# A four-layer graph network on eight cores: row-tiled attention scores, and plain fp32 products in place of most split ones

## What was changed

- Layer 1 scores: the DMA stacks are gone. q and k are plain fp32 on their natural rows, and each head's product contracts 32 partitions of its own row tile; two row tiles write two banks in turn.
- Plain fp32 products for layers 0, 1 and 3, the edge columns' product, the second attention of layer 2 and its feed-forward. The three fp32r products stay for layer 2's large ones (`gx`, `hT`, `wh3`).
- Leaky ReLU is one parametric-ReLU activation on ScalarE. Signs are turned: masks are +1e9, VectorE takes a minimum and the exponential has scale -1, so the step that negated the maximum is gone. Layer 2's first logits come from one small product with selection matrices (`SRC`, `DST`), in two halves.
- Loads are cut and ordered by need, over the queues of SyncE and ScalarE; the first layer's attention row is broadcast by a matmul; the second bias rows are added by matmuls.
- ScalarE copies half of the transposed probabilities (heads 1 and 3), and the heads' product of a pair is one stage.
- Each engine has its own order list. The last pair's end is done graph by graph.

```diff
-_COLS = [("W0", C * (D + 2)), ("Wq", C * D), ...
-ORDER = [x.split(".") for x in """
...
+ORDER = {engine: [x.split(".") for x in text.split()] for engine, text in {
+    "PE": """
...
-        def three(pe, dst, a, b, start, stop):
...
             def natural(g, bank, off, width, xt_, b, w):
                 for c in range(C):
-                    last = three(pe, g.bank(bank, slice(off, off + width)), part(xt_, ALL, c, node(b)), part(w, ALL, c, slice(0, width)),
-                                 c == 0, c == C - 1)
+                    made = T_.matmul(g.bank(bank, slice(off, off + width)), xT[:, c, node(b)], w[:, c, 0:width], start=begin and c == 0,
+                                     stop=end and c == C - 1)
...
-            def stack(name, order):
-                    for j, which in enumerate(order):
-                        for r in range(R):
-                            sp.dma_start(f(to[DH * j:DH * (j + 1), r]), f(src[which][DH * r:DH * (r + 1)])) \
-                              .then_inc(S[f"stack{g.i}"], 16)
...
             def scores(u):
-                    T_.matmul(g.bank(u % 2), ident_b[:], mask_r[:].rearrange("p r n -> p (r n)"), start=True, stop=False)
-                    for r in range(R):
-                        last = T_.matmul(g.bank(u % 2, slice(r * P, (r + 1) * P)), g.qs[:, r, t, node(b)], g.ks[:, r, t, node(b)],
-                                         start=False, stop=r == R - 1)
+                    for w in range(2):
+                        T_.matmul(g.bank(w), ident_b[:], mask_r[:].rearrange("p r n -> p (r n)"), start=True, stop=False)
+                    for t in range(C):
+                        for b in range(G):
+                            for w in range(2):
+                                r, j = 2 * u + w, 2 * t + b
+                                made = T_.matmul(g.bank(w, slice(j * P, (j + 1) * P)), g.qq[r * DH:(r + 1) * DH, t, node(b)],
+                                                 g.kk[r * DH:(r + 1) * DH, t, node(b)], start=False, stop=j == R - 1)
...
             def g2a(b):
-                    edges(g, b, part(g.e2, ALL, b, slice(0, H2)), part(g.e2, ALL, b, slice(H2, 2 * H2)), mask2_r[:]).then_inc(S["z2_ps"], 1)
+                    T_.matmul(g.bank(b), ident_b[:], mask2_r[:].rearrange("p h n -> p (h n)"), start=True, stop=False)
+                    T_.matmul(g.bank(b), g.ee[:, node(b)], SRC[:].rearrange("p h n -> p (h n)"), start=False, stop=False)
+                    for h in range(H2):
+                        made = T_.matmul(g.bank(b, slice(h * P, (h + 1) * P)), DST[:, h], g.ee[:, node(b)], start=False, stop=h == H2 - 1)
...
-            def leaky(g, n, z, m, small, b=""):
-                V.tensor_tensor(m, m, z, ALU.max).then_inc(S[n + "_l"], 1)
-                V.tensor_reduce(small(0), m, AX, ALU.max).then_inc(S[n + "_l"], 1)
-                V.tensor_scalar(small(1), small(0), -1.0, None, ALU.mult).then_inc(S[n + "_top"], 1)
+            def leaky(dst, src, slope, **kw):
+                return copy(dst, src, ACT.Prelu, scale=slope, alpha=1.0 / slope, **kw)
...
+            def least(n, m, small, count):
+                V.tensor_reduce(small(0), m, AX, ALU.min).then_inc(S[n + "_top"], 1)
...
+            def probsT(u):
+                def fn(g):
+                    act.wait_ge(S["p1_ps"], g.pe(f"p{u}"))
+                    copy(g.pT[u][:].rearrange("p j n -> p (j n)"), g.bank(1)).then_inc(S["p1b"], 1)
```

More of the change, by code:

```diff
@@ L24 @@
 H2 = 4
-MASK = -1.0e9
+MASK = 1.0e9
 EPS = 1e-5
 SLOPE0, SLOPE2 = 0.2, 0.01
-STACK = 16 * 2 * 3 * R
 SCALE = 1.0 / float(np.sqrt(DH))
[L32 to L42, removed]
@@ L71 @@
 RANK = {}
-for _stage, _pair in ORDER:
-    RANK[_stage, _pair] = sum(s.rstrip("0123456789") == _stage.rstrip("0123456789") for s, _ in RANK)
+for _engine, _list in ORDER.items():
+    for _stage, _pair in _list:
+        RANK[_engine, _stage, _pair] = sum(e == _engine and s.rstrip("0123456789") == _stage.rstrip("0123456789") for e, s, _ in RANK)
 _ROWS = ["bo", "b2", "gamma", "beta", "b3"]
@@ L135, in build @@
[L135 to L142, removed]
@@ L175, in build @@
+        adj_i = at(3, 9, "adj_i", [P, P], I32)
+        att0_row, ones_row = at(2, 12, "att0_row", [1, 2 * D]), at(2, 13, "ones_row", [1, P])
         class Pair:
             def __init__(g, i):
[L179 to L183, removed]
@@ L206, in __init__ @@
-                g.e0, g.e2, g.e3 = ((hi[:, i], lo[:, i]) for hi, lo in (e0, e2, e3))
+                flat, halves, half = [P, G, D], [P, C, G * P], [P, G, P]
+                g.xt, g.xn, g.wh = at(i, 0, "xt", halves), at(i, 1, "xn", flat), at(i, 2, "wh", [P, G, D + 2])
+                g.m0, g.p0, g.x1T = at(i, 4, "m0", half), at(i, 4.5, "p0", half), at(i, 5, "x1T", halves)
+                g.qq, g.kk, g.val, g.xr = at(i, 6, "qq", halves), at(i, 7, "kk", halves), at(i, 8, "val", flat), at(i, 9, "xr", flat)
@@ new lines, in __init__ @@
+                g.sm = at(i, 10, "sm_a", [P, R, P]), at(i, 11, "sm_b", [P, R, P])
+                g.pT = tuple(at(i, u, f"pT_{u}", [P, R, P]) for u in (12, 13, 2, 3))
+                g.oT, g.x2n = at(i, 0, "oT", halves), at(i, 14, "x2n", flat)
+                g.x2T, g.ee, g.xb = at(i, 5, "x2T", halves), at(i, 6, "ee", [P, G * P], F32R), g.x2n
+                g.m2, g.p2 = at(i, 2, "m2", [P, G, H2, P]), (at(i, 12, "p2_hi", [P, G, H2 * P], F32R), at(i, 10, "p2_lo", [P, G, H2 * P], F32R))
+                g.hT = at(i, 2, "hT_hi", [P, H2, C, G * P], F32R), at(i, 6, "hT_lo", [P, H2, C, G * P], F32R)
@@ new lines, in build @@
+        names = """att0_in attH_in W0_in Wqkv_in Wo_in bo_in adjt_in Wh_in Wout_in W3_in adj_in cols_in rows_in ident picks ones ones_row chain
+            masks adjt att0_ps att0 W0a W0_all Wouta_p Wout_hi Wout_lo Wa_z Wa_p Wh_hi Wh_lo Wa_ok Wouta_ok rows_ok brows bq_ok
+            xt_in0 xt_in1 xt_in2 xt_in3 xn_in0 xn_in1 xn_in2 xn_in3
+            wh_ps wh wc_ps wc z0_ps g0_m g0_top g0_p g0_s g0_r p0_ps p0 av0_ps
+            y0 n0_st n0_rs x1 x1T_ps x1T xr q_ps q k_ps k v_ps v
+            s_ps smin s_p s_rec s_pn p1_ps p1 p1b o_ps o wo_ps
+            y1 n1_st n1_rs x2 x2T_ps x2T x2_hi x2_lo xb er_ps er_h er
+            z2_ps g2_m g2_top g2_p g2_r g2_pn p2_ps p2 p2_lo g_ps g g1
+            h_ps h_n h_e h_f h_hi h_lo wh3_ps wh3
+            z3_ps g3_m g3_top g3_p g3_r p3_ps p3 av3_ps o3_e o3_e1 o3
+            oT_ps oT f1_ps hid f2_ps y2 n2_st n2_rs n2g y3
+            n3_st n3_rs x3 x3T_ps x3T mj_ps mi_ps x3m mj am_ps
+            y4 t_y t_st t_rs t_x n4_st n4_rs x4 out""".split()
@@ L340, in _ @@
-            sp.wait_ge(S["out"], 16 * NG)
+            load_t(turns[0])
+            load_t(turns[1])
+            load_n(turns[0])
+            load_t(turns[2])
+            sp.dma_start(wqkvo[:, 0:3].rearrange("p k c d -> p (k c d)"), weight("Wq", 3 * C * D)).then_inc(S["Wqkv_in"], 16)
+            load_t(turns[3])
+            load_n(turns[1])
+            sp.dma_start(rowsb[:, 0], rows[:, 0]).then_inc(S["bo_in"], 16)
+            load_n(turns[2])
+            load_n(turns[3])
+            sp.dma_start(Wo.rearrange("p c d -> p (c d)"), weight("Wo", C * D)).then_inc(S["Wo_in"], 16)
@@ new lines, in _, with ones @@
+            nc.gpsimd.memset(ones_f[:], 0.0).then_inc(S["ones"], 1)
+            nc.gpsimd.memset(first_p[:], -1.0).then_inc(S["ones"], 1)
+            def ones(tile, begun, first, pattern, done):
+                nc.gpsimd.affine_select(out=tile, in_=begun, compare_op=ALU.not_equal, fill=1.0, base=-first, pattern=pattern,
+                                        channel_multiplier=1).then_inc(S[done], 1)
+            pool.wait_ge(S["ident"], 3)
+            ones(ident[:], ident[:], 0, [[-1, P]], "ident")
@@ new lines, in xb, with deviation @@
+            def xb(g):
+                if g.first:
+                    pool.wait_ge(S["rows_in"], 16)
+                pool.wait_ge(S["x2T_ps"], g.all)
+                pool.wait_ge(S["x2_lo"], g.all)
+                nc.gpsimd.tensor_tensor(g.xb[:], g.x2n[:], row["beta"], ALU.add).then_inc(S["xb"], 1)
+            def deviation(k):
+                def fn(g):
+                    if g.last and k == 4:
+                        for b in range(G):
+                            pool.wait_ge(S["t_st"], 2 * b + 2)
+                            nc.gpsimd.tensor_tensor(g.ve[:, k, b:b + 1], g.mv[:, k, b, 1:2], eps_t[:, 0:1], ALU.add).then_inc(S["t_rs"], 1)
+                            pool.wait_ge(S["t_rs"], 2 * b + 1)
+                            nc.gpsimd.tensor_tensor(g.rs[:, k, b:b + 1], g.ve[:, k, b:b + 1], pow_t[:, 0:1], ALU.pow).then_inc(S["t_rs"], 1)
+                        return
+                    pool.wait_ge(S[f"n{k}_st"], g(2, 2))
+                    nc.gpsimd.tensor_tensor(g.ve[:, k], g.mv[:, k, :, 1], eps_t[:], ALU.add).then_inc(S[f"n{k}_rs"], 1)
+                    pool.wait_ge(S[f"n{k}_rs"], g(1, 2))
+                    nc.gpsimd.tensor_tensor(g.rs[:, k], g.ve[:, k], pow_t[:], ALU.pow).then_inc(S[f"n{k}_rs"], 1)
```

(157 more changed lines are left out.)

1104 lines of the change are left out of this document (484 added, 620 removed).

## The program it belongs to

```python
# layer 0: attention from two edge columns
Wh = x @ W;  e = (Wh @ a_src)[:, None] + (Wh @ a_dst)[None, :]
x = LN(x + softmax(mask(leaky(e, 0.2))) @ Wh)
# layer 1: multi-head attention, 8 heads of 32 features
q, k, v = h @ Wq.T + bq, h @ Wk.T + bk, h @ Wv.T + bv
x = LN(x + concat(softmax(mask(q_h @ k_h.T / sqrt(32))) @ v_h) @ Wo.T + bo)
# layer 2: 4 heads of 256 features, then one of 256 over the 1024; slope 0.01
h = elu(softmax(mask(leaky(f1_h + f2_h))) @ (x @ W_h))          # 4 heads
o = elu(softmax(mask(leaky(g1 + g2))) @ (h @ W_out))
y = relu(o @ w1 + b1) @ w2 + b2 + o
x = LN(x + LN(y) * gamma + beta)
# layer 3: message passing
x = LN(x + deg * (x @ Wi.T + b) + adj @ (x @ Wj.T))
```

## The kernel as it stood

| what | value |
|---|---|
| median of 3 runs (lowest, highest) | 281.87 us (280.99, 282.43) |
| span of the profiled execution, slowest core | 280.7 us |
| spans of the eight cores | 275.7 to 280.7 us |
| mean granted TensorE clock, median of die 0 / die 1 | 0.881 / 0.876 |
| TensorE busy | 208.9 us (74%), 1447 instructions |
| VectorE busy | 202.3 us (72%), 575 instructions |
| ScalarE busy | 145.1 us (52%), 434 instructions |
| GpSimd busy | 118.4 us (42%), 125 instructions |
| chain that ended last | PE 50%, DVE 27%, SyncE's queue 8%, ACT 5%, DMA 3%, issue 3%, POOL 2% |

### Profiler output for the unedited kernel

The page is one execution under the profiler, slowest core; times in us unless marked ns, Lnnn a source line. Parts: engine busy times, 40 slices in busy tenths (PEclk is TensorE's granted clock), DMA queues, the critical chain, the costliest instruction groups (busy, mean ns, idle before and its releaser), DMA issues.

```text
span 280.7 us, 4350 instructions; the slowest of 8 cores (275.7 to 280.7 us)
## 1 busy us (share of the span) xinstructions
PE 208.9 (74%) x1447; PEld 187.9 (67%) x1456; DVE 202.3 (72%) x575; ACT 145.1 (52%) x434; POOL 118.4 (42%) x125
## 2 busy tenths in 40 slices
PE   0066782751788649599869999999999996895870
PEld 0065682751577549487768799999999995773760
DVE  0755677899898724887877986366577468979975
ACT  1035333542648714657286899848798536431210
POOL 1142550823574502251764243932535741574412
PEclk9997597795879966986987999999999999799595
DMA  6999404434203343300000000000000000000013
GB/s 155 297 338 303 179 5 105 103 90 103 51 0 86 93 103 85 85 2 1 2 0 0 2 1 2 0 0 2 0 4 0 2 0 1 2 0 0 1 37 112
DMA packets 9254, 16.54 MB, mean 59 GB/s; under 512 B 2064, under 2 KB 4368, under 8 KB 8720
## 3 DMA queue, kind: packets, MB, share of 16 engines
q1 hardware_dynamic: 9232, 16.26, 20.4%
HBM read 8.92 MB, written 1.05 MB: 36 GB/s over the span
## 4 chain that ended last, share of the span: by engine, by line
PE 50%; DVE 27%; SPq 8%; ACT 5%; DMA 3%; issue 3%; POOL 2%; POOLq 0%; DVEq 0%; ACTq 0%
PE ps L231 13%; PE ps L233 12%; PE ps L232 12%; SPq L314 7%; DVE scrap L651 6%; DVE n_bn L751 3%; PE ps L1004 2%; PE ps L1092 2%; PE ps L1030 2%; DMA adjt_i<-in_adj_t 2%; DVE top L745 2%; PE ps L1103 2%; DMA ks<-kk_hi 1%; PE ps L1026 1%; DVE x2n L764 1%
## 5 line engine op out<-in xcount | busy, mean ns | idle before, releaser
L524 ACT ACTIVATE sm<-ps,s1neg 128x128 f32<-128x128 f32 x64 | 22.6, 369 | 18.6 <-DVE s1neg L817 16.6
L384 POOL TENSOR_TENSOR sm<-sm,s1rec 128x512 f32<-128x512 f32 x16 | 16.6, 1039 | 31.5 <-DVE s1rec L823 31.5
L410 POOL TENSOR_TENSOR hT_lo<-he,hT_hi 128x512 fp32r<-128x512 f32 x16 | 20.4, 1289 | 18.3 <-ACT hT_hi L577 18.3
L364 POOL TENSOR_TENSOR n_ve<-n_mv,eps_t 128x2 f32<-128x2 f32 x20 | 4.2, 210 | 40.7 <-DVE n_mv L756 40.7
L231 PE MATMUL ps<-w_lo,xT_hi 128*128 128x258 f32 x16 | 7.0, 437 | 16.6 <-DVEq L693 16.6
L891 DVE SCALAR_TENSOR_TENSOR he<-he,ps 128x512 f32<-128x512 f32 x16 | 10.9, 686 | 11.7 <-ACT he L458 11.6
L458 ACT ACTIVATE wh_hi<-ps 128x256 fp32r<-128x256 f32 (+1 forms) x20 | 8.5, 425 | 20.3 <-PE ps L233 15.5
L231 PE MATMUL ps<-hT_lo,w_hi 128*128 128x256 f32 x64 | 18.3, 286 | 0.0
L231 PE MATMUL ps<-w_lo,hT_hi 128*128 128x258 f32 x64 | 18.3, 286 | 0.0
L1092 PE MATMUL ps<-ks,qs 96*128 96x128 f32 x64 | 15.2, 378 | 4.1 <-DMA ks<-kk_hi 4.1
L233 PE MATMUL ps<-hT_hi,w_hi 128*128 128x256 f32 x64 | 18.0, 282 | 0.0
(11 more groups left out here) (230 smaller groups left out, 865.6 us busy)
## 6 DMA issues: line engine op xcount, KB each, us to landing
qs<-xT_hi SPq DMA_DIRECT2D x32, 64.0 KB, 2.0
ks<-kk_hi SPq DMA_DIRECT2D x32, 64.0 KB, 2.0
xt<-in_x_t SPq DMA_DIRECT2D x4, 256.0 KB, 11.0
xn<-in_x_n SPq DMA_DIRECT2D x4, 256.0 KB, 12.3
raw_Wqkvo<-in_weights SPq DMA_DIRECT2D x1, 1024.0 KB, 8.0
att_h<-in_att_rows SPq DMA_DIRECT2D x2, 512.0 KB, 11.1
raw_Wh<-in_weights SPq DMA_DIRECT2D x1, 1024.0 KB, 14.4
raw_Wout<-in_weights SPq DMA_DIRECT2D x1, 1024.0 KB, 18.2
```

What stands on the lines that cost most here:

```text
L384: nc.gpsimd.tensor_tensor(g.sm[:], g.sm[:], g.s1rec[:, u % 2].unsqueeze(2).to_broadcast([P, R, P]), ALU.mult).then_inc(S["s_pn"], 1)
L410: nc.gpsimd.tensor_tensor(g.hT[1][:, h], g.he[:, h % 2].rearrange("p (c n) -> p c n", c=C), f(g.hT[0][:, h]), ALU.subtract).then_inc(S["h_ ...
L524: last = nc.scalar.activation(g.sm[:, r], g.bank(u % 2, slice(r * P, (r + 1) * P)), ACT.Exp, bias=g.s1neg[:, u % 2, r:r + 1], scale=SCALE, ...
```

## Measured

The kernel now needs 25.1% less time.

The changed kernel took 211.26 us (median of 4 runs, 210.85 to 211.82), the kernel before 281.83 us beside it: a ratio of 0.7486, 95% interval 0.7458 to 0.7514. The span of the profiled execution fell from 280.7 to 209.6 us. In some executions the cores of one die take longer at a lower granted clock, so times are those of the others, and "one run" marks a kernel that has only one such.

The account below looks back on a forecast made before the run. It took latency and side work to bound the kernel to about 140 us, TensorE from 170 to 200, VectorE the end. Gains of 14 + 6 + 14 + 8 + 10 less 6 made 46, so 236 us, 8 times in 10 between 218 and 256.

Parts of the forecast that it names:

- the stacks: SyncE's stack issues and their landings leave the path: about 20 us, of which 14 us count as gain.
- the start: First matmuls no longer wait for split inputs and folded columns: 6 us gained in the first 20 us.
- VectorE's side work: Low halves, negation, leaky maximum, half the probability copies: 50 of VectorE's 202 us go, worth 14 us.
- the edge products: TensorE's 96 broadcast products for edges shrink to a third: about 8 us gained.
- the end: VectorE's stretch, busy 17.6 of 20 us, loses its low halves and their handoffs: 10 us gained.
- the price of plain products: At 0.45 us per 256-column product, some 176 products add 12 us of TensorE time, half on the path: plus 6.
- the stretch before 140 us: Up to about 140 us: latency and side work, TensorE busy 23.3 of 30 us between 80 and 110 us.
- The slower outcome: Plain products take 0.85 us at half clock and TensorE binds layers 0, 1 and 3: near 288 us, chance 0.06.

## Looking back

### Why the time fell by far more than predicted

**The main cause is the order of work on each engine, which the prediction left out of its sum.** It named, for 46 us, the stacks, the start, VectorE's side work, the edge products, the end, and the price of plain products; the separate lists for each engine had no term. With only those lists replaced by the old common one, and every instruction of the changed kernel kept, the kernel took 270.5 us (one run) against 211.3: 59.2 of the 70.6 us gained. (About 4 of them come from a granted clock of 0.81 near the end, on its slowest core and one other.) TensorE's work was then about the same (200.2 against 197.0 us), but it idled 49.3 us where the changed kernel idles 12.6, and lost 19.2 us to a low clock where the changed one, from 20 us on, loses none. The step that failed is the reading of the stretch before 140 us: TensorE was busy 23.3 of 30 us there at a clock of 0.78, and the prediction took this for latency that goes with the part that the chain names. It should have asked why a four-pair pipeline with other work ready was idle at all. Each engine takes its list in order, so in the common order a small result (a copy of 0.41 us) that stands behind 16 folding products on VectorE keeps TensorE idle for 7.55 us. This shows that the gain needs the new order with the new instructions. What the new order would give the old instructions wasn't measured, and it is one common list that was tried.

**The clock was a missing term, and a large one.** The kernel before lost 24.8 us to it (busy time times one less the granted clock, summed over the trace), the changed one nothing by the same sum. In the kernel with the common order the granted clock is 0.72, then 0.50 (1.2 GHz), where TensorE was busy 0.96 and 1.48 of 5 us, and 1.00 (2.4 GHz) again in the second of two stretches with 3.50 and 4.27 of 5. The start has it too, where no clock is recorded: in the changed kernel 256-column records are 0.427 us apart up to 19.2 us and 0.217 from 19.5 us on, an estimated loss of 7.4 us (2.6 in the kernel before, whose TensorE starts late). The Trainium skill, page "TensorE: Matmul & The Clock Gate", Part 1, says that the throttled state is the default and that activity releases it; the rows agree. Against the kernel before, then, 59.2 us less idle time came with about 20 us less lost to the clock. This is no fixed rate: with the stacks taken from the kernel before, the eight cores idled 60.6 to 65.2 us each and lost from 18.9 to 37.9.

**"Without the stacks 14 us are won": no gain, taken alone.** With the scores read as plain fp32 from 32 partitions and the stacks gone, the kernel before took 295 us against 282.5. Four of its cores stayed at 278.6 to 279.5 us, where the kernel before has 275.7 to 280.7; the slowest lost 13.1 us more to the clock. The chain had shown about 20 us of SyncE's issues, but not what they bought: four stacked products take 0.40 us at full clock, four plain ones 1.08. The row tiles, which the prediction didn't price, make this good: two tiles at work bring eight heads to 1.09 us, and without them the changed kernel took 220.6 us against 211.3. The Trainium skill, page "TensorEngine Tiling (Array Packing)", Gotcha 1, has different row tiles write to different PSUM banks, as this kernel's two banks in turn do; no run here tried one bank.

**"VectorE loses 50 us, worth 14": the amount low, the worth high.** VectorE's busy time fell by 68.6 us (202.3 to 133.7). Plain products alone on the kernel before took 27.8 us off it and gained 5.4 us (0.7 to 9.4 by the interval), though TensorE's work rose by 11.2 us at the same time. Together with the missing stacks the kernel took 289.7 us, slower than before. An engine's busy time is worth only what waits for it, and in the old order others waited anyway.

**"Plain products add 12 us to TensorE, half on the path": the size about held.** A plain product of 256 columns takes 0.433 us at full clock (allowed: 0.45), three split ones 0.35 (taken as 0.38), and with the plain products alone the work of the kernel before rose by 11.2 us. "Half on the path" wasn't measured by itself; in the changed kernel 9.3 us more, from score products without row tiles, is the full price of them, while 14.3 us less in layer 2 gave back 4.5, with ScalarE busy 17.98 of 20 us there and on 24% of the chain. The Trainium skill, page "FP8 and Floating Point Precision", TensorE Precision Notes, counts four passes for true fp32; the trace roughly agrees, with 0.433 us against 0.117 for one split product, a factor of 3.7.

**The slower outcome was added up wrong.** It had 80 us for plain products of 0.85 us at half clock, less 46, on 282: that is 316 us and not 300, and no row stands behind the overlap that brings it to 288. Its sign did show, for a while: up to 19.2 us a plain product takes 2 times 0.427 us.

**"The start gives 6 us, the end 10": the start was small beside its stretch, the end too large.** Up to the first hidden state of layer 2 the changed kernel wins 60.9 us, and 43.4 of them go with the common order; from the last one to the end it wins 3.2. At the end VectorE had been busy 17.6 of 20 us and still has 26.33 of the 30 from 170 on, and the plain products of the feed-forward and layer 3 keep TensorE busy beside it (29.48 of 30). The loads matter in the new order: with the old ones the changed kernel waits 9.9 us for inputs and took 220.1 us. The edge products, forecast at 8 us, were not run apart.

**What stays open.** The parts don't add: old loads cost 8.8 us in the new order and nothing in the old (269.8 against 270.5), and with order and loads both old all the rest of the change gains 12.8 us over the kernel before. Whether the stacks under engine lists of their own would do as well wasn't tried, nor which engine's list matters most; of the common order's 59.2 us only the folding blocks were taken apart (262.0 against 270.5, 8.5 us). The common list is that of the kernel before with its stages mapped to the new ones; another common list might do better.

### What to carry to other kernels

When the busiest engine idles a quarter of the span while others' busy time is lower still, price the order of each engine's list before any instruction: look for the small result that stands behind a long block on its engine. Count idle time of TensorE with the clock that it brings down, and look at the time from product to product where the profile has no clock record yet. And before taking away what the chain of waits names, ask what it bought: the dearest wait (the stack DMAs) paid for the cheapest products.

### What the runs showed of the hardware

- A plain fp32 product is two records in the profile, each 0.217 us after the last at 256 columns and full clock. The count of such a group is twice that of its products, and its mean time that of half a product.
- Plain fp32 products of 128 columns on 32 partitions, at full clock: in two row tiles with two banks in turn 16 records take 1.09 us, in one row tile 8 records take 1.08 us.
- The granted clock can stay low in a stretch that the records show as busy: with the stacks taken from the kernel before, one core's TensorE is busy 20.00 of 20 us from 120 on at a clock of 0.52, while four cores of the same execution lose half as much to the clock over the kernel (18.9 to 20.6 us against 37.9).
- With TensorE busy 94% of the span on all eight cores of the changed kernel, the mean clock was 0.984 to 0.994. In the changed kernel with the common order, at 80 to 82%, it was 0.81 in two stretches of 14 to 17 us near the end, on two of the eight cores.
- Before the trace's first clock record the profile prints a clock of 1.00, whatever it is: in the changed kernel the products up to 19.2 us run at half of it.
